# The rounded values of an 8-bit attention block: made by GpSimd in place of VectorE, stored by SyncE in place of GpSimd

## The chip, the cores and the metric

One core of a Trainium2 chip. The metric is the device time of one execution, in microseconds (us), as the median of the runs shown. The engines are TensorE (PE, matmul; PEld its weight loads), VectorE (DVE), ScalarE (ACT), GpSimd (POOL) and SyncE (SP, which here only issues DMAs).

## The reference

A two-layer vision model over 128 images of 64x64: 16 tokens an image (T = 2048), 192 features, 12 heads of 16. The first layer has an attention with relative positions and a routed feed-forward. The second has the attention below, in which everything is rounded to 8-bit numbers by one scale for a whole tensor, and then a feed-forward with 8 experts, 2 of them for each token. The change lies in the second attention:

```python
def fake_quant(x, bits=8):
    qmax = 2.0 ** (bits - 1) - 1.0
    scale = jnp.maximum(jnp.max(jnp.abs(x)) / qmax, 1e-08)
    q = jnp.clip(jnp.round(x / scale), -qmax - 1.0, qmax) * scale
    return x + jax.lax.stop_gradient(q - x)

qkv = fake_quant(x) @ fake_quant(w_qkv) + b_qkv
q, k, v = ...                                   # per image, 12 heads, 16 tokens of 16
attn = jnp.einsum('bhnd,bhmd->bhnm', fake_quant(q), fake_quant(k)) * hd ** (-0.5)
attn = fake_quant(jax.nn.softmax(attn, axis=-1))
out = jnp.einsum('bhnm,bhmd->bhnd', attn, fake_quant(v))
out = fake_quant(out) @ fake_quant(w_proj) + b_proj
```

## The kernel before

One program for five engines, written out by hand as blocks. Each block gives every engine a list of instructions in a fixed order, with semaphore waits between engines; a block ends in a barrier of all engines. The tokens are 16 tiles of 128 (NT), taken in 8 pairs (PAIRS). A rounded number is kept as a bfloat16 integer: adding and subtracting ROUND = 1.5 * 2^23 rounds it, and the scales are multiplied in later.

The block before the score stage (L1137) makes queries, keys and values (`vall`, float32) and ends with a maximum over all tokens: GpSimd's partition_all_reduce at L1182, and from it the scales `qi` on VectorE. In the same block GpSimd adds a bias to 16 tiles (L1180).

The block at L1277 has the score stage and, with no barrier between, the stage in which the values are weighed.

- **ScalarE**, per pair: round the keys (L1370, L1374), round the queries and set them apart (L1378, L1383); three pairs later the exponential (L1387).
- **VectorE**, per pair, in this order: `total` of pair n-4 (L1313), `shift` of pair n-2 (the maximum L1305, its subtraction L1308), `values` of pair n (L1320 scales and adds ROUND, L1324 subtracts it and clips, into one of two buffers `pair16`, which the trace names v and scores), and `keys` of pair n (two L1331: keys times a mask of heads, for TensorE). After the eighth pair it takes the minimum of the sums (L1338, L1341) and waits for GpSimd's all-reduce of it (L1295) to make the shares (L885 to L1346).
- **TensorE**: 32 small matmuls a pair (L1361), as soon as the keys of the pair are ready.
- **GpSimd**: four stores a pair (L1292, 24 KB each) of the rounded values to a scratch tensor in HBM, in an order by key; they wait for `v5`, VectorE's count of finished pairs. Then the all-reduce.
- **SyncE**: six loads a pair (L1274, 16 KB each), which read the scratch tensor back as blocks on a diagonal. They wait for the four stores of their pair. There are places for 7 pairs (PLACES); the eighth pair's loads wait in the second stage until the first place is free.

In the second stage VectorE divides (L1408) and rounds (L1414), pair after pair, into the same two buffers `pair16`. Its first L1408 therefore waits for all 32 stores of the values, and for the scale that follows the all-reduce. TensorE turns the shares (L1448) and multiplies them with the values (L1461); SyncE then loads the weights of the experts (L1113).

Of the kernel before, what the change touches and what calls it, by code (L numbers as in the profile page):

```python
# [19 lines left out]
ALU = mybir.AluOpType  # L20
# [13 lines left out]
E = 192  # L34
EH = E // 2
# [15 lines left out]
QMAX = 127.0  # L51
ROUND = 1.5 * 2.0 ** 23


def ds(start, size):
    return bass.ds(start, size)


def wait(eng, semaphore, count):

    if isinstance(count, int) and count <= 0:
        return
    eng.wait_ge(semaphore, count)
# [39 lines left out]
def unrolled(n, stages):  # L103

    for s in range(n + max(lag for _, lag in stages)):
        for stage, lag in stages:
            if 0 <= s - lag < n:
                stage(s - lag)


def tower(nc, a, out):
    ctx = ExitStack()
    with ctx:
        def sb(name, shape, dt=F32):
            return ctx.enter_context(nc.sbuf_tensor(name, shape, dt))
# [5 lines left out]
        def sem(name):  # L121
            return ctx.enter_context(nc.semaphore(name))
# [70 lines left out]
        xn = sb("xn", [P, 2, E])  # L193
# [23 lines left out]
        qi = sb("qi", [P, 8])  # L217
# [18 lines left out]
        vall = sT[:, 0:NT * E].rearrange("p (n e) -> p n e", n=NT)  # L236
# [34 lines left out]
        v_scr16 = nc.dram_tensor("v_scratch16", [S, 2 * NT, IPT, EH], BF16, kind="Internal").ap()  # L271

        def by_key(scratch, t, u, g):

            return scratch[:, ds(2 * t + 2 * g - u, 1), :, :].rearrange("j x b e -> (x b) j e")

        def on_diagonal(scratch, n, m):

            return scratch[:, 4 * n:4 * n + 4, :, m * D:(m + 1) * D].rearrange("j x b d -> j (x b) d")
# [192 lines left out]
        PAIRS = S // 2  # L472
# [419 lines left out]
        WQ_, WP_, X_, Q_, K_, V_, P_, O_ = range(8)  # L892
# [238 lines left out]
        PLACES = len(places16)  # L1131
# [5 lines left out]
        with nc.Block() as block:  # L1137
# [106 lines left out]
        qr5, q5, kr5, k5, vr5, v5, s_ps5, maxed5, low5, exp5, sum5, inv5, am5, pr5, sc5 = (sem(n) for n in (  # L1244
            "qr5", "q5", "kr5", "k5", "vr5", "v5", "s_ps5", "maxed5", "low5", "exp5", "sum5", "inv5", "am5", "pr5",
            "sc5"))
        k_ready = [sem(f"k_ready{u}") for u in range(2)]
        counted = sem("counted")
        v_stored16 = [sem(f"v_stored16_{u}") for u in range(2)]
# [9 lines left out]
        pair16 = [v16[:, :, :].rearrange("p u e -> p (u e)"), x16[:, 0, 0:2 * E]]  # L1259
# [12 lines left out]
        def load_v16(sp, n):  # L1272
            for m in range(HG):
                sp.dma_start(v_slots16[n % PLACES][m * S:(m + 1) * S, :, m * D:(m + 1) * D], on_diagonal(v_scr16, n, m))\  # L1274
                    .then_inc(v_ready16[n], 16)

        with nc.Block() as block:  # L1277
            @block.sync
            def _(sp):
                sp.wait_ge(zeroed, 16 * (PLACES - 2))  # L1280
                for n in range(PLACES):
                    sp.wait_ge(v_stored16[n % 2], 64 * (n // 2 + 1))
                    load_v16(sp, n)

            @block.gpsimd
            def _(pool):
                for n in range(PAIRS):
                    pool.wait_ge(v5, n + 1)
                    for k in range(2):
                        t = 2 * n + k  # L1290
                        for g in range(2):
                            pool.dma_start(by_key(v_scr16, t, k, g), pair16[n % 2][:, k * E + g * EH:k * E + (g + 1) * EH])\  # L1292
                                .then_inc(v_stored16[n % 2], 16)
                pool.wait_ge(am5, 2)
                nc.gpsimd.partition_all_reduce(peaks[:, P_:P_ + 1], peak[:, P_:P_ + 1], P, RMAX).then_inc(pr5, 1)  # L1295

            @block.vector
            def _(dve):
# [15 lines left out]
                                            by_head(e_all[:, 2 * n:2 * n + 2, :].rearrange("p t e -> p (t e)")),  # L1314
                                            AX.X, ALU.add).then_inc(sum5, 1)

                def values(n):
                    xn_pair = xn[:, :, :].rearrange("p u e -> p (u e)")
                    wait(dve, v5, n)
                    nc.vector.tensor_scalar(xn_pair, vall[:, 2 * n:2 * n + 2, :].rearrange("p t e -> p (t e)"),  # L1320
                                            qi[:, V_:V_ + 1], ROUND, ALU.mult, ALU.add).then_inc(vr5, 1)
                    dve.wait_ge(vr5, n + 1)
                    wait(dve, v_stored16[n % 2], 64 * (n // 2))
                    nc.vector.tensor_scalar(pair16[n % 2], xn_pair, ROUND, QMAX, ALU.subtract, ALU.min).then_inc(v5, 1)  # L1324

                def keys(n):
                    dve.wait_ge(k5, n + 1)
                    wait(dve, s_ps5, n - 1)
                    shape = [EH, 2 * IPT, HG, S]
                    for g in range(2):  # L1330
                        nc.vector.tensor_tensor(  # L1331
                            kbd16[:, n % 2, g, :, :].rearrange("p b (m j) -> p b m j", m=HG),
                            k16[:, n % 2, g, :].rearrange("p (b j) -> p b j", j=S).unsqueeze(2).broadcast_to(shape),
                            kmask16[:, :, :].unsqueeze(1).broadcast_to(shape), ALU.mult).then_inc(k_ready[n % 2], 1)

                unrolled(PAIRS, [(total, 4), (shift, 2), (values, 0), (keys, 0)])
                dve.wait_ge(sum5, PAIRS)
                nc.vector.tensor_reduce(small[:, 0, 0:1], sums.rearrange("p t m -> p (t m)"), AX.X, ALU.min)\  # L1338
                    .then_inc(am5, 1)
# [631 lines left out]
```

## Time and profile before

| | |
|---|---|
| median of 3 runs | 761.43 us (761.07 to 763.29) |
| the profiled execution: its time | 762.38 us |
| its span | 760.7 us |
| busy, share of the span | PE 84%, PEld 61%, DVE 55%, ACT 34%, POOL 24% |
| mean granted clock of TensorE | 0.848 |
| score stage | 426.3 to 463.3 us |

The span runs from the first instruction to the last; the time of the execution holds what lies around it too. The shares of busy time are averages over stages that differ in what limits them. The score stage is 37 us of 760.7, and the rows below are of it, with some from other stages where they show an instruction of a kind that the change adds.

### The profile page before, as it was taken

How to read it: one execution, taken by the hardware profiler on the slowest of the kernel's cores; microseconds unless marked ns; L12 is line 12 of the kernel's file. 1: busy time of each engine (PE TensorE's matmuls, PEld its weight loads, DVE VectorE, ACT ScalarE, POOL GpSimd, SP SyncE). 2: the span in 40 equal slices, each digit the busy share in tenths (PEclk: the TensorE clock that was granted, in tenths of full speed). 3: DMA queues.
4: the chain of work that ended last, by engine and by line, in shares of the span. 5: the costliest groups of instructions: out<-in, count | busy, mean ns of one | idle time of the engine just before them, and what ended most of it. 6: DMA issues, size and time to landing. Idle time of an engine off the chain costs nothing. (4 is left out here: it accounts for less than half of the span.)

```text
span 760.7 us, 14554 instructions
## 1 busy us (share of the span) xinstructions
PE 640.1 (84%) x4576; PEld 464.7 (61%) x4576; DVE 418.5 (55%) x1098; ACT 259.4 (34%) x644; POOL 184.6 (24%) x218
## 2 busy tenths in 40 slices
PE   6699998949988999999948316586799999999991
PEld 6589997948864555555524214473377777777771
DVE  0156665147847666565568898687544444444440
ACT  0123333414541111111237785541133434344440
POOL 3012121042223000000004450000334454455422
PEclk9799999558989999999965555555799999999997
DMA  9833221245002000000032153897112322332223
GB/s 290 153 94 96 88 82 22 47 119 75 8 1 33 1 1 0 1 0 1 0 90 67 21 51 56 201 276 233 51 27 49 51 43 47 51 48 42 49 22 99
DMA packets 94520, 51.09 MB, mean 67 GB/s; under 512 B 68117, under 2 KB 86710, under 8 KB 94422
## 3 DMA queue, kind: packets, MB, share of 16 engines
q1 hardware_dynamic: 81058, 36.47, 20.4%
q0 software_dynamic: 10048, 11.51, 8.7%
q10 hardware_dynamic: 3348, 2.28, 1.3%
q8 instruction: 35, 0.57, 0.3%
q14 instruction: 31, 0.25, 0.1%
HBM read 35.52 MB, written 13.31 MB: 64 GB/s over the span
## 5 line engine op out<-in xcount | busy, mean ns | idle before, releaser
L1871 POOL DMA_INDIRECT sums_of<-xn,token_i x39 | 61.8, 1584 | 99.9 <-ACT xn L1849 94.4
L1780 PE MATMUL bank<-weights,big 128*128 x468 | 82.7, 327 | 1.4 <-ACT big L1840 1.4
L1026 DVE SCALAR_TENSOR_TENSOR h<-bank,comb,h 128x192 f32<-128x192 f32 x144 | 50.4, 411 | 56.1 <-PE bank L940 56.1
L1780 PEld LDWEIGHTS bank<-weights,big 128*128 128x128 f32 x468 | 75.1, 190 | 2.2 <-issue 2.2
L927 PE MATMUL bank<-xnT,weights 128*128 128x512 f32 x144 | 69.8, 608 | 0.5 <-PEq L490 0.5
L968 ACT ACTIVATE qks<-bank 128x512 f32<-128x512 f32 x36 | 21.5, 597 | 131.3 <-PE bank L931 127.6
L940 PEld LDWEIGHTS bank<-weights,qks 128*128 128x128 f32 x288 | 47.0, 194 | 28.9 <-issue 19.0
L940 PE MATMUL bank<-weights,qks 128*128 128x192 f32 x288 | 57.7, 345 | 2.6 <-DVE h L1026 2.6
L1755 PE MATMUL bank<-qks,big 128*128 x156 | 57.0, 488 | 0.7 <-ACT big L1826 0.6
L1864 POOL DMA_INDIRECT xnT<-x_rows,token_i x39 | 38.2, 980 | 74.4 <-DVE token_i L1630 62.8
L1840 ACT ACTIVATE big<-bank,b1c 128x128 f32<-128x128 f32 x117 | 34.4, 365 | 46.7 <-PE bank L1769 46.7
L1641 DVE COPY big<-bank 128x384 f32<-128x384 f32 x39 | 21.8, 558 | 42.9 <-PE bank L1760 42.9
L1649 DVE TENSOR_SCALAR big<-bank,b1c 128x128 f32<-128x128 f32 x117 | 33.9, 345 | 20.2 <-PE bank L1769 20.0
L509 POOL DMA_DIRECT2D v_scratch<-vt x32 | 19.3, 604 | 101.3 <-DVE vt L608 101.2
L1658 DVE TENSOR_TENSOR big<-bank,xload 128x192 f32<-128x192 f32 x39 | 14.0, 358 | 50.9 <-PE bank L1780 50.9
L931 PE MATMUL bank<-xnT,weights 64*128 64x512 f32 x144 | 40.7, 641 | 0.0
L927 PEld LDWEIGHTS bank<-xnT,weights 128*128 128x128 f32 x144 | 27.0, 196 | 20.1 <-issue 20.1
L1832 ACT ACTIVATE big<-bank 128x384 f32<-128x384 f32 x39 | 19.1, 490 | 58.6 <-PE bank L1760 58.6
L527 PE MATMUL bank<-wtok,xload 128*128 128x192 f32 x192 | 35.4, 337 | 3.1 <-PEq L362 3.1
L1760 PE MATMUL bank<-qks,big 64*128 64x384 f32 x156 | 35.7, 535 | 0.0
L527 PEld LDWEIGHTS bank<-wtok,xload 128*128 128x128 f32 x192 | 33.3, 198 | 3.3 <-issue 3.3
L1755 PEld LDWEIGHTS bank<-qks,big 128*128 128x128 f32 x156 | 26.6, 191 | 11.6 <-issue 1.3
(290 smaller groups left out, 1190.4 us busy)
## 6 DMA issues: line engine op xcount, KB each, us to landing
xload<-in_x SPq DMA_DIRECT2D x16, 384.0 KB, 3.2
weights<-in_L_ffn_W SPq DMA_DIRECT2D x8, 576.0 KB, 7.2
big<-in_L_tok_proj_weight SPq DMA_DIRECT2D x4, 576.0 KB, 8.1
weights<-vbd SPq DMA_DIRECT2D x4, 576.0 KB, 8.0
qks<-in_L_ffn_W SPq DMA_DIRECT2D x4, 576.0 KB, 5.3
qks<-in_L_ffn_W SPq DMA_DIRECT2D x12, 192.0 KB, 5.8
v_scratch<-vt POOLq DMA_DIRECT2D x32, 48.0 KB, 2.1
pos_scratch<-big SPq DMA_DIRECT2D x8, 192.0 KB, 1.9
```

The costliest lines, as they stand in the source:

```text
L527: mm = nc.tensor.matmul(bank[u][:, 0:E], xload[:, u, k * P:(k + 1) * P], wtok[:, k, :], start=(k == 0), stop=(k == KC - 1))
L927: nc.tensor.matmul(bank[2 * (e % 3) + w][:, :], w13a[:, w, e, :], xnT_p[:, w, cols], start=True, stop=False)
L931: mm = nc.tensor.matmul(bank[2 * (e % 3) + w][:, :], w13b[rows, e, :], xnT_p[rows, 1 - w, cols], start=False, stop=True)
L940: mm = nc.tensor.matmul(bank[6 + k // 2][:, (k % 2) * E:(k % 2 + 1) * E], hidden0[:, e % 3, k * P:(k + 1) * P], w2[:, e, :], start=True, s ...
L1026: nc.vector.scalar_tensor_tensor(tile, bank[6 + k // 2][:, (k % 2) * E:(k % 2 + 1) * E], comb[:, ds(blk * TPB + k, 1), e:e + 1].rearrange( ...
L1649: nc.vector.tensor_scalar(hiddenT[:, u, FH + c * P:FH + (c + 1) * P], bank[3][:, c * P:(c + 1) * P], b1c[:, ds(expert, 1), FC // 2 + c:FC ...
L1755: nc.tensor.matmul(bank[r][:, 0:FH], xsT[:, u, 0, :], w1_main[:, ds(expert, 1), r * FH:(r + 1) * FH].rearrange("p a f -> p (a f)"), start= ...
L1760: nc.tensor.matmul(bank[r][:, 0:FH], xsT[rows, u, 1, :], rest_now[rows, u, :], start=False, stop=True).then_inc(up9, 1)
L1780: mm = nc.tensor.matmul(bank[6 + u][:, 0:E], hiddenT[:, u, c * P:(c + 1) * P], w2_all[:, ds(expert, 1), c, :].rearrange("p a n -> p (a n)" ...
L1840: nc.scalar.activation(hiddenT[:, u, c * P:(c + 1) * P], bank[2][:, c * P:(c + 1) * P], ACT.Relu, bias=b1c[:, ds(expert, 1), c:c + 1].rear ...
L1864: pool.indirect_dma_start(out=xs[:, t % XS, :], out_offset=None, in_=x_rows, in_offset=bass.IndirectOffsetOnAxis(ap=token_i[:, t:t + 1], a ...
L1871: pool.indirect_dma_start(out=sums_of, out_offset=bass.IndirectOffsetOnAxis(ap=token_i[:, t:t + 1], axis=0), in_=xn[:, t % 2, :], in_offse ...
```

## The change

The two instructions of `values` go from VectorE's list to GpSimd's, unchanged in shape, with the waits that they had. The 32 stores go from GpSimd's list to SyncE's, where the four stores of pair n stand ahead of the six loads of pair n-1. Buffers and semaphores stay.

```diff
--- before.py
+++ after.py
@@ -1278,19 +1278,28 @@
             @block.sync
             def _(sp):
                 sp.wait_ge(zeroed, 16 * (PLACES - 2))
-                for n in range(PLACES):
-                    sp.wait_ge(v_stored16[n % 2], 64 * (n // 2 + 1))
-                    load_v16(sp, n)
+                for n in range(PAIRS + 1):
+                    if n < PAIRS:
+                        sp.wait_ge(v5, n + 1)
+                        for k in range(2):
+                            for g in range(2):
+                                sp.dma_start(by_key(v_scr16, 2 * n + k, k, g),
+                                             pair16[n % 2][:, k * E + g * EH:k * E + (g + 1) * EH])\
+                                    .then_inc(v_stored16[n % 2], 16)
+                    if 1 <= n <= PLACES:
+                        sp.wait_ge(v_stored16[(n - 1) % 2], 64 * ((n - 1) // 2 + 1))
+                        load_v16(sp, n - 1)
 
             @block.gpsimd
             def _(pool):
                 for n in range(PAIRS):
-                    pool.wait_ge(v5, n + 1)
-                    for k in range(2):
-                        t = 2 * n + k
-                        for g in range(2):
-                            pool.dma_start(by_key(v_scr16, t, k, g), pair16[n % 2][:, k * E + g * EH:k * E + (g + 1) * EH])\
-                                .then_inc(v_stored16[n % 2], 16)
+                    xn_pair = xn[:, :, :].rearrange("p u e -> p (u e)")
+                    wait(pool, v5, n)
+                    nc.gpsimd.tensor_scalar(xn_pair, vall[:, 2 * n:2 * n + 2, :].rearrange("p t e -> p (t e)"),
+                                            qi[:, V_:V_ + 1], ROUND, ALU.mult, ALU.add).then_inc(vr5, 1)
+                    pool.wait_ge(vr5, n + 1)
+                    wait(pool, v_stored16[n % 2], 64 * (n // 2))
+                    nc.gpsimd.tensor_scalar(pair16[n % 2], xn_pair, ROUND, QMAX, ALU.subtract, ALU.min).then_inc(v5, 1)
                 pool.wait_ge(am5, 2)
                 nc.gpsimd.partition_all_reduce(peaks[:, P_:P_ + 1], peak[:, P_:P_ + 1], P, RMAX).then_inc(pr5, 1)
 
@@ -1313,15 +1322,6 @@
                     nc.vector.tensor_reduce(sums[:, 2 * n:2 * n + 2, :].rearrange("p t m -> p (t m)"),
                                             by_head(e_all[:, 2 * n:2 * n + 2, :].rearrange("p t e -> p (t e)")),
                                             AX.X, ALU.add).then_inc(sum5, 1)
-
-                def values(n):
-                    xn_pair = xn[:, :, :].rearrange("p u e -> p (u e)")
-                    wait(dve, v5, n)
-                    nc.vector.tensor_scalar(xn_pair, vall[:, 2 * n:2 * n + 2, :].rearrange("p t e -> p (t e)"),
-                                            qi[:, V_:V_ + 1], ROUND, ALU.mult, ALU.add).then_inc(vr5, 1)
-                    dve.wait_ge(vr5, n + 1)
-                    wait(dve, v_stored16[n % 2], 64 * (n // 2))
-                    nc.vector.tensor_scalar(pair16[n % 2], xn_pair, ROUND, QMAX, ALU.subtract, ALU.min).then_inc(v5, 1)
 
                 def keys(n):
                     dve.wait_ge(k5, n + 1)
@@ -1333,7 +1333,7 @@
                             k16[:, n % 2, g, :].rearrange("p (b j) -> p b j", j=S).unsqueeze(2).broadcast_to(shape),
                             kmask16[:, :, :].unsqueeze(1).broadcast_to(shape), ALU.mult).then_inc(k_ready[n % 2], 1)
 
-                unrolled(PAIRS, [(total, 4), (shift, 2), (values, 0), (keys, 0)])
+                unrolled(PAIRS, [(total, 4), (shift, 2), (keys, 0)])
                 dve.wait_ge(sum5, PAIRS)
                 nc.vector.tensor_reduce(small[:, 0, 0:1], sums.rearrange("p t m -> p (t m)"), AX.X, ALU.min)\
                     .then_inc(am5, 1)
```

The instructions of GpSimd around the start of the block, as the two programs have them (`v` and `scores` are the two buffers, `v5` counts pairs of rounded values). Before:

```order
L1182 ISA
L1182 ISA peaks<-peak 128x3 [waits am4]
L1137 UNCONDITIONAL_BRANCH
L1285 UNCONDITIONAL_BRANCH [waits barrier_Pool_Activation_PE_DVE_SP_gather]
L1292 DMA v_scratch<-v 8x16x96 [waits v5]
L1292 DMA v_scratch<-v 8x16x96 x3
L1292 DMA v_scratch<-scores 8x16x96 [waits v5]
L1292 DMA v_scratch<-scores 8x16x96 x3
```

After:

```order
L1182 ISA peaks<-peak 128x3 [waits am4]
L1137 UNCONDITIONAL_BRANCH
L1293 UNCONDITIONAL_BRANCH [waits barrier_Pool_Activation_PE_DVE_SP_gather]
L1298 ISA
L1298 TENSOR_SCALAR xn<-qks,qi 128x384
L1302 TENSOR_SCALAR v<-xn 128x384 [waits vr5]
L1298 TENSOR_SCALAR xn<-qks,qi 128x384 [waits v5]
L1302 TENSOR_SCALAR scores<-xn 128x384 [waits vr5]
```

Four DMA issues a pair have become two arithmetic instructions a pair, and an ISA instruction, which the code does not name, stands ahead of the first of them. The end of that list, up to the all-reduce that waits for VectorE's minimum (`am5`):

```order
L1298 TENSOR_SCALAR xn<-qks,qi 128x384 [waits v5]
L1302 TENSOR_SCALAR v<-xn 128x384 [waits v_stored16_0,vr5]
L1298 TENSOR_SCALAR xn<-qks,qi 128x384 [waits v5]
L1302 TENSOR_SCALAR scores<-xn 128x384 [waits v_stored16_1,vr5]
L1304 ISA
L1304 ISA peaks<-peak 128x1 [waits am5]
```

A second such instruction stands between the last value and the all-reduce; before, the stores were followed by the all-reduce alone. SyncE's list from the start of the block, before (DMAs to `v_scratch` are stores, those from it loads):

```order
L1278 UNCONDITIONAL_BRANCH [waits barrier_Pool_Activation_PE_DVE_SP_release]
L1274 DMA vbd<-v_scratch 16x32x16 [waits v_stored16_0,zeroed]
L1274 DMA vbd<-v_scratch 16x32x16 x5
L1274 DMA vbd<-v_scratch 16x32x16 [waits v_stored16_1]
L1274 DMA vbd<-v_scratch 16x32x16 x5
L1274 DMA weights<-v_scratch 16x32x16 [waits v_stored16_0]
L1274 DMA weights<-v_scratch 16x32x16 x5
```

After:

```order
L1278 UNCONDITIONAL_BRANCH [waits barrier_Pool_Activation_PE_DVE_SP_release]
L1286 DMA v_scratch<-v 8x16x96 [waits v5,zeroed]
L1286 DMA v_scratch<-v 8x16x96 x3
L1286 DMA v_scratch<-scores 8x16x96 [waits v5]
L1286 DMA v_scratch<-scores 8x16x96 x3
L1274 DMA vbd<-v_scratch 16x32x16 [waits v_stored16_0]
L1274 DMA vbd<-v_scratch 16x32x16 x5
L1286 DMA v_scratch<-v 8x16x96 [waits v5]
L1286 DMA v_scratch<-v 8x16x96 x3
L1274 DMA vbd<-v_scratch 16x32x16 [waits v_stored16_1]
L1274 DMA vbd<-v_scratch 16x32x16 x5
```

Each six loads now stand behind the four stores of the next pair, in one queue of 32 stores and 42 loads.

## Rows read from the trace of the kernel before

**Rows 1.** Stretch: busy us of PE, PEld, DVE, ACT, POOL; clock; DMA share; GB/s
```profile
442.00:450.00 8.00, 1.66 (x64) 1.30 (x64) 7.86 (x15) 7.84 (x12) 4.70 (x8) 0.50 0.52 48
```

**Rows 2.** Timeline of VectorE: start us, us, instruction, idle before
```profile
441.86 0.41 DVE L1320 TENSOR_SCALAR xn<-qks,qi 128x384 f32<-128x384 f32 x1
...
442.58 1.82 DVE L1331 TENSOR_TENSOR weights<-xnT,pkbd 96x1536 bf16<-96x1536 bf16 x2
...
446.55 1.81 DVE L1331 TENSOR_TENSOR weights<-xnT,pkbd 96x1536 bf16<-96x1536 bf16 x2
...
454.50 1.81 DVE L1331 TENSOR_TENSOR weights<-xnT,pkbd 96x1536 bf16<-96x1536 bf16 x2
...
462.45 0.15 DVE L885 TENSOR_SCALAR qs<-peaks 128x1 f32<-128x1 f32 x1
...
463.31 0.56 DVE L1408 TENSOR_TENSOR xload<-big,vt 128x384 f32<-128x384 f32 x1
```

**Rows 3.** Timeline of ScalarE, the score stage
```profile
426.32 0.81 ACT L1370 ACTIVATE st<-qks,rounding,qi 96x512 f32<-96x512 f32 x1 [3.42 <-PEq L1137]
...
440.44 0.80 ACT L1370 ACTIVATE st<-qks,rounding,qi 96x512 f32<-96x512 f32 x1
...
443.87 0.80 ACT L1370 ACTIVATE xt<-qks,rounding,qi 96x512 f32<-96x512 f32 x1
...
451.55 0.72 ACT L1374 ACTIVATE xnT<-xt,rounding 96x512 bf16<-96x512 f32 x1
```

**Rows 4.** Timeline of GpSimd, end of the score stage
```profile
454.87 2.36 POOL L1292 DMA_DIRECT2D v_scratch<-scores  x4 [1.62 <-DVE scores L1324]
461.27 0.37 POOL L1295 PARTITION_ALL_REDUCE peaks<-peak  x1 [4.03 <-DVE peak L1341]
```

**Rows 5.** Line L1292, GpSimd's stores: ns min/median/max, first and last start us
```profile
L1292 POOL DMA_DIRECT2D v_scratch<-v x16: 594/594/820, 427.5 to 452.7; - x16
...
DMA to landing us min/median/max: 1.9/2.3/3.6
```

**Rows 6.** Lines L1180 and L1182, and two rows of the timeline there
```profile
L1180 POOLq MODIFY_POOL_CONFIG  x2: 11/11/11, 391.7 to 391.8; - x2
L1182 POOLq MODIFY_POOL_CONFIG  x2: 8/8/8, 408.0 to 408.1; - x2
...
391.66 5.55 SPq L1175 DMA_DIRECT2D weights<-vbd  x4
...
398.92 3.36 POOL L1180 TENSOR_TENSOR h<-h,bproj 128x192 f32<-128x192 f32 x6 [8.31 <-issue]
```

**Rows 7.** Line L661 of GpSimd, and a memset of 3072 elements
```profile
L661 POOL TENSOR_SCALAR sdevs<-meanvars x16: 221/222/439, 176.4 to 219.2; 128x1 f32<-128x1 f32 x16
...
L914 POOL MEMSET weights<- 96x3072 f32 x1 | 2.6, 2649 | 0.0
```

**Rows 8.** Line L1144 of VectorE: from 399 us (beside L1180), and from 409
```profile
L1144 DVE TENSOR_SCALAR scores<-xn x6: 285/564/728, 398.9 to 407.7; 128x192 bf16<-128x192 f32 x6
...
L1144 DVE TENSOR_SCALAR scores<-xn x4: 260/260/261, 409.7 to 414.7; 128x192 bf16<-128x192 f32 x4
```

**Rows 9.** SyncE: timeline; then lines L1274 and L630 (ns min/median/max)
```profile
455.01 3.19 SPq L1274 DMA_DIRECT2D xnT<-v_scratch  x6
466.65 4.20 SPq L1274 DMA_DIRECT2D vbd<-v_scratch  x6
...
493.92 2.26 SPq L1113 DMA_DIRECT2D qks<-in_L_ffn_W  x4
...
L1274 SPq DMA_DIRECT2D vbd<-v_scratch x4: 499/566/1541, 432.6 to 435.4; - x4
L1274 SPq DMA_DIRECT2D weights<-v_scratch x24: 303/487/1419, 439.1 to 454.5; - x24
L1274 SPq DMA_DIRECT2D vbd<-v_scratch x18: 303/487/1733, 431.7 to 470.4; - x18
...
L630 SPq DMA_DIRECT2D qks<-v_scratch x36: 312/486/1487, 133.6 to 189.9; - x36
```

## The prediction, made before the changed kernel ran

> **What bounds the kernel now.** I read the table of stretches first [rows 1]. In the score stage, 426.3 to 463.3 us, VectorE (DVE) is busy 7.86 us of the 8 in its middle, ScalarE 7.84, GpSimd 4.70, TensorE 1.66; the clock is granted at 0.50 (1.2 GHz), its lower level, so it cannot fall. The timeline of DVE then shows the cycle [rows 2]: pair 4 starts its key products at 442.58 and pair 5 at 446.55, 3.97 us later. The two value instructions take 0.72 of this (441.86 to 442.58). The timeline of ScalarE shows the runner-up [rows 3]: it goes from one instruction to the next, and its cycle is 3.43 us (440.44 to 443.87). DVE's last key products start at 454.50 although ScalarE has the last keys rounded at 452.27 (451.55 + 0.72): **2.23 us is all that the stage can win** from an emptier DVE, since the tail after them (softmax of the last pairs, minimum, all-reduce) is unchanged.
>
> The stage ends for DVE at 463.31, with the first L1408 [rows 2]. That instruction waits for two things: the scale, which comes by way of GpSimd's all-reduce at 461.27 [rows 4], and the landing of all 32 stores of the values, since it is about to overwrite the two buffers which they read. Today the last four stores are issued from 454.87, in 2.36 us [rows 4], and land 2.3 us later [rows 5], at about 459.5, so that this second wait is over 3.8 us before it counts. It has no more slack than that, and both things that the change does are put in front of it.
>
> **What is taken away.** Sixteen DVE instructions, 0.72 us a pair or 5.8 in all, of which 2.23 could reach the end, as said. Also 32 stores of some 0.59 us each on GpSimd's queue [rows 5], which nobody waits for: worth nothing.
>
> **What is added on GpSimd, before its first value.** The program's rows show an instruction ahead of the first L1298 that is not in the code: a switch of the code that GpSimd has loaded (MODIFY_POOL_CONFIG in the trace), as there is wherever the queue goes from the all-reduce to arithmetic or back. The kernel has one ahead of L1180 and one ahead of L1182 [rows 6]. The second is hidden in a long wait; the first is issued at 391.7 to 391.8, with the block (SyncE's first DMA starts at 391.66), and the first addition starts at 398.92, idle for "issue". That is 7.1 us. The block of the score stage starts at 426.32 [rows 3], so that the first value instruction starts at 433.5. The Trainium skill (GPSIMD Engine Reference, 2.1 Instruction dispatch) puts the first call of freshly loaded code at about 6 us (5.95). By that the sum below would be 1.2 us less; the trace has a duration of its own, and the difference may lie in the DMA traffic beside it.
>
> **The value instruction on GpSimd** is not in the trace; it makes 128x384 from one tensor with two operations. From below: 0.22 for a 128x1 tensor_scalar plus 384 elements at the rate of a memset (2.66 us for 3072, 0.87 ns each), 0.55 us. From above: the additions of L1180, 3.36 us for six of 192 elements or 2.9 ns an element, 1.12 us. I take 0.8, in the middle: one input as the lower row, but arithmetic as the upper [rows 6, 7]. A pair is two in a chain, with 0.1 us between them. DVE's key products run beside them, and here the two engines get in each other's way: L1144 of DVE takes 0.26 us alone and 0.56 (up to 0.73) while L1180 runs [rows 8]. I add 0.3 for the first pair: v5 reaches 1 at 433.5 + 1.6 + 0.1 + 0.3 = **435.5**. For DVE the same collision, 0.3 to 0.5 us on each of 16 key products, is 5 to 8 us; the all-reduce that follows its chain would come at 461.3 - 2.2 + 8 = 467 at most, well before the waits below. So I cost it at nothing; without that cover it would be the bound.
>
> **What is added on SyncE.** Its queue now holds, per pair, four stores and six loads in turn, as the program's rows show; a load of pair n-1 stands behind the stores of pair n. The loads show the price of an issue [rows 9]: back to back six take 3.19 us, 0.53 each; only the first after a pause is short (0.30 to 0.35, some 0.40 to the next start). Nothing says that a store is cheaper: the loads of L630, twice as large, have the same median of 0.49. Ten issues are 5.3 us a pair, more than DVE's 3.97 and more than GpSimd's two instructions: **SyncE becomes the bound of the stage**. Ahead of the last of the 32 stores stand 31 stores and 36 loads: 67 x 0.53 = 35.5 us. Besides, three of 48 loads took 1.42, 1.54 and 1.73 us instead of 0.49, for no reason that I can see; they lie 15 to 18 us apart (2 of them in 36 us), or one in 16 (4 in 68). I take three, 3.2 us. Bounds for an issue: from below 0.40 for the stores, as for a first one; from above 0.56, as in the four loads of L1113, 2.26 us. I take 0.53, from the queue's own loads.
>
> **The sum.** The last store is issued at 435.5 + 35.5 + 3.2 = 474.2 and lands 2.3 us later, at 476.5. The other wait of L1408 now has a second code switch in front of its all-reduce. GpSimd's last value waits for the stores of pair 5 (48th in the queue): 435.5 + 47 x 0.53 + 2 x 1.07 = 462.5, landed 464.8, written 465.7; switch 7.1, all-reduce 0.37, then the 0.86 us from 462.45 to 463.31 in which DVE makes the shares: 474.1. So the stores decide, by 2.4 us. L1408 moves from 463.31 to 476.5, **+13.2 us**. What comes behind keeps its distance: the six loads of the seventh pair are issued by 478 and wanted six pairs after L1408, and SyncE's next loads wait for the first result (466.65 today, 3.3 after L1408), then 479.8 [rows 9]. The profiled execution took 762.38 us (span 760.7); it would take 775.6. The median of the runs is 0.95 lower, 761.43, and I forecast **774.6**. Range of this case: low end with value instructions of 0.55 and no collision (434.7), stores at 0.40 and no long issue, 468.5 for the stores and 467.8 for the scale, +5.2 or 766.6; high end with instructions of 1.12 and twice the collision (436.4 to 436.7), issues of 0.56 and three long ones, 479.7, +16.4 or 777.8.
>
> **Rivals.**
> *Issue is cheap, and the kernel gets faster.* If SyncE's queue is no obstacle, the stage is left with ScalarE's cycle, and wins its 2.23 us: 759.2. The point from which it decides is on SyncE's queue: 435.5 + 67 c + 2.3 stays under 463.3 only for c up to 0.38 us. For it: first issues of 0.30 to 0.35. Against: 0.53 in every group of back-to-back loads. The Trainium skill (DMA: Bandwidth & Descriptors, "Issuing engines are not separate DMA queues") speaks for this rival: where a DMA is issued changes only the sequencer's own time, which it calls usually small. Here 68 of them stand in one queue, and I give the rival 4%.
> *No code switch is paid*, as if the change's GpSimd instructions were in what is loaded. Then the first pair is there at 428.4, and L1408 at 469.4: +6.1, 767.5. Against: L1180's idle 8.31 us. 7%.
> *GpSimd is the bound.* An instruction there may take far more, with DVE's key products (0.95 us, two a pair) in its way. The chain 433.5 + 16 p + 7.1 + 1.3 passes 476.5 for p over 2.16 us; at 2.5 it ends at 481.9, +18.6, 780.0. Against: nothing of such size in rows 6 and 7. 8%.
> The rest, 81%, is the forecast.
>
> **How the numbers follow.** 774.6 is the likeliest case. The range 767 to 779 takes in most of its bounds and the second rival; out of it stay the first and third and the tail of low ends, under 20%. A measurement can tell 0.3%, 2.3 us, from nothing: the first rival is just at that edge, so faster 0.03, same 0.02, slower 0.95.
>
> **What would show it.** Right: GpSimd's first L1298 at about 433.5 behind an idle "issue" of some 8 us; instructions of 0.55 to 1.1 us there; SyncE issuing without a pause from about 435.5 to 478, pairs 5.3 us apart; DVE and TensorE done with the scores by 465 and then idle for 10 us or more; the first L1408 at 476 to 477, released by a DMA. Wrong: L1408 released by GpSimd's all-reduce with SyncE idle between pairs (then GpSimd is the bound), stores of 0.3 to 0.4 us, or key products that stretch to 2 us each, which would make DVE late itself.

## The result, and the profile after

The changed kernel takes **772.7 us** (median of 5 runs, 772.21 to 776.45); the kernel before, in the same session, 761.43 (5 runs, 759.55 to 763.29). The medians differ by 11.3 us. The ratio, which is taken over all runs, is 1.0155, 95% interval [1.0136, 1.0174], or 11.8 us (10.4 to 13.2); run again beside other kernels the change gave 1.0161 [1.014, 1.0182]. The prediction was 774.6 us, 1.9 above the measured median, with a range of 767 to 779.

The profiled execution took 776.45 us (span 774.8), 3.7 above its median. Executions differ by 2 to 4 us in all, partly before and behind the stage, so the readings below are taken from the start of the block (the first rounding of queries on ScalarE, L1370: 426.32 before, 425.63 after):

| us | before | after |
|---|---|---|
| first store issued, after the block's start | 1.14 | 10.15 |
| first L1408, after the block's start | 36.99 | 51.75 |
| L1408 to the next block's first instruction on ScalarE (L1794) | 17.19 | 15.29 |
| whole block | 54.18 | 67.04 |

The block is 12.9 us longer: 14.8 us more to L1408, and 1.9 us less behind it. The first stretch of the next table answers to [rows 1], the second is the time in which the kernel now waits. The columns are busy us of PE, PEld, DVE, ACT and POOL with their instructions, then clock, DMA share and GB/s.

```profile
442.00:450.00 8.00, 1.66 (x64) 1.29 (x64) 7.76 (x12) 7.84 (x13) 6.53 (x5) 0.50 0.37 32
465.00:475.90 10.90, 0.00 (x0) 0.00 (x0) 0.76 (x4) 0.00 (x0) 1.87 (x2) 0.50 0.40 34
```

VectorE is no emptier in the middle (7.76 us of 8, before 7.86): it now runs at ScalarE's pace, 3.42 us a pair (the key products of 444.77 and 448.19 below) in place of 3.97, and its idle waits are short. Then comes the price: in 10.9 us TensorE and ScalarE do nothing and VectorE 0.76 us. The clock stays at its lower level in both stretches, as before.

GpSimd's timeline after, start us, us, instruction, idle before:

```profile
432.93 0.57 POOL L1298 TENSOR_SCALAR xn<-qks,qi 128x384 f32<-128x384 f32 x1 [8.25 <-issue]
433.59 2.10 POOL L1302 TENSOR_SCALAR v<-xn 128x384 bf16<-128x384 f32 x1
...
438.05 2.07 POOL L1298 TENSOR_SCALAR xn<-qks,qi 128x384 f32<-128x384 f32 x1
...
454.97 1.49 POOL L1302 TENSOR_SCALAR scores<-xn 128x384 bf16<-128x384 f32 x1 [4.17 <-DMA v_scratch<-scores]
...
466.19 1.49 POOL L1302 TENSOR_SCALAR scores<-xn 128x384 bf16<-128x384 f32 x1 [3.44 <-DMA v_scratch<-scores]
473.78 0.38 POOL L1304 PARTITION_ALL_REDUCE peaks<-peak  x1 [6.10 <-issue]
```

And the changes of code ahead of its first value and of its all-reduce (lines L1298 and L1304: ns, first and last start us):

```profile
L1298 POOLq MODIFY_POOL_CONFIG  x2: 11/11/11, 425.7 to 425.7; - x2
```

Line L1304 there:

```profile
L1304 POOLq MODIFY_POOL_CONFIG  x2: 11/11/11, 468.0 to 468.0; - x2
```

The first change is issued with the block, at 425.7, and the first value starts 7.2 us later. The second follows the last value (466.19 + 1.49 = 467.68), is issued at 468.0, and the all-reduce starts 5.8 us later. In between GpSimd waits for stores (4.17, 3.43 and, in the row of 466.19, 3.44 us), so that it is not the bound. SyncE's timeline after (L1286 stores, L1274 loads), then the line of its stores (ns min/median/max):

```profile
435.78 2.57 SPq L1286 DMA_DIRECT2D v_scratch<-v  x4
...
446.69 4.30 SPq L1274 DMA_DIRECT2D vbd<-v_scratch  x6
...
453.50 3.10 SPq L1274 DMA_DIRECT2D weights<-v_scratch  x6
456.64 2.42 SPq L1286 DMA_DIRECT2D v_scratch<-v  x4
459.11 3.10 SPq L1274 DMA_DIRECT2D weights<-v_scratch  x6
...
473.48 2.42 SPq L1286 DMA_DIRECT2D v_scratch<-scores  x4
475.94 3.10 SPq L1274 DMA_DIRECT2D xnT<-v_scratch  x6
```

Line L1286 there:

```profile
L1286 SPq DMA_DIRECT2D v_scratch<-scores x16: 570/571/577, 438.4 to 475.3; - x16
```

Each row of that timeline, shown or not, begins 0.04 to 0.05 us after the last one ended, from 435.78 to 479.04: the queue never pauses. Pairs follow each other every 5.61 us (453.50 to 459.11). VectorE's timeline after answers to [rows 2]:

```profile
433.07 2.41 DVE L1331 TENSOR_TENSOR weights<-xnT,pkbd 96x1536 bf16<-96x1536 bf16 x2
...
444.77 1.82 DVE L1331 TENSOR_TENSOR weights<-xnT,pkbd 96x1536 bf16<-96x1536 bf16 x2
...
448.19 2.15 DVE L1331 TENSOR_TENSOR weights<-xnT,pkbd 96x1536 bf16<-96x1536 bf16 x2
...
458.37 1.33 DVE L1342 RECIPROCAL vt<-vt 128x192 f32<-128x192 f32 x1
474.26 0.15 DVE L885 TENSOR_SCALAR qs<-peaks 128x1 f32<-128x1 f32 x1 [14.56 <-POOL peaks L1304]
...
477.38 0.56 DVE L1408 TENSOR_TENSOR xload<-big,vt 128x384 f32<-128x384 f32 x1 [2.29 <-DMA v_scratch<-scores]
```

Its chain up to the minimum ends at 458.3, 32.7 us after the block's start, where it was 34.8 before (L1342 starts at 461.08). The gain is 2.0 us, and it is lost in 14.56 us of waiting for GpSimd. L1408 then waits once more, 2.29 us, for the stores.

The last view shows what the prediction had not looked at: the end of the block (line L1277), before and after, and the first instruction of the next one on ScalarE.

```profile
L1277 POOLq DRAIN  x1: 3097/3097/3097, 477.1 to 477.1; - x1
L1277 DVEq DRAIN  x1: 365/365/365, 478.0 to 478.0; - x1
```

The timeline of ScalarE there:

```profile
480.50 0.71 ACT L1794 ACTIVATE xload<-xnT,rounding,small 128x384 f32<-128x384 f32 x1 [2.92 <-PEq L1277]
```

The same two views after:

```profile
L1277 POOLq DRAIN  x1: 482/482/482, 491.2 to 491.2; - x1
L1277 DVEq DRAIN  x1: 367/367/367, 492.1 to 492.1; - x1
```

The timeline of ScalarE there:

```profile
492.67 0.71 ACT L1794 ACTIVATE xload<-xnT,rounding,small 128x384 f32<-128x384 f32 x1 [1.03 <-PEq L1277]
```

At its end a block drains each engine. Before, GpSimd's DRAIN takes 3.10 us (477.1 to 480.2) and is the last to end; after, 0.48 us, and VectorE's (492.1 to 492.5) is the last. That this is where the 1.9 us come from, the drain experiment below shows.

### The profile page after: what moved, and what is told of

It is laid out like the page before. It is cut to its first block and busy times, and to the rows that moved or that the text cites. A ratio compares the mean times of both kernels' runs of the same rounds, so it can differ in the third digit from the quotient of the medians.

```text
span 774.8 us, 14558 instructions
## 1 busy us (share of the span) xinstructions
PE 640.9 (83%) x4576; PEld 463.5 (60%) x4576; DVE 413.9 (53%) x1082; ACT 259.7 (34%) x644; POOL 187.4 (24%) x202
```

## The experiments

The theory after the result has four parts: (a) SyncE's queue sets L1408; (b) the late start is GpSimd's change of code; (c) a second change of code stands close behind; (d) GpSimd's DRAIN costs 0.08 us for each DMA that it issued, and is paid at the block's end. Rivals: the values on GpSimd are themselves too slow, so that the stores hardly matter; or the order of SyncE's queue, not its length, is at fault. All runs are given with their L1408 and whole block, counted from the block's start as above (54.18 us before).

### Only the stores moved

`values` stays on VectorE; SyncE has the list of the change.

```diff
+                for n in range(PAIRS + 1):
+                    if n < PAIRS:
+                        sp.wait_ge(v5, n + 1)
...
+                    if 1 <= n <= PLACES:
...
+                        load_v16(sp, n - 1)
...
-                            pool.dma_start(by_key(v_scr16, t, k, g), pair16[n % 2][:, k * E + g * EH:k * E + (g + 1) * EH])\
```

> The values stay on VectorE, only the 32 stores go to SyncE. Queue theory (the 68 issues on SyncE up to the last store set the end of the score stage, with 0.61 us a store and 0.525 a load as the changed kernel shows): the first store 1 us after the block starts, the last one 31 x 0.61 + 36 x 0.525 + two long issues = 40 us later, landed at 43 us; the first L1408 (37.0 us after the block's first ScalarE instruction in the kernel before, 51.8 in the changed one) at 43, released by a DMA, and the kernel 6 us slower than before. GpSimd theory (its code switches and slow instructions set the end, SyncE's queue only follows them): 37 us and no difference, since GpSimd then has nothing but the all-reduce.

Measured: 766.71 us, ratio 1.0066 [1.0045, 1.0086]; L1408 (here L1409) at 43.8 us, block 59.05. Rows of SyncE's and VectorE's timelines:

```profile
454.48 2.42 SPq L1286 DMA_DIRECT2D v_scratch<-scores  x4
...
460.08 2.42 SPq L1286 DMA_DIRECT2D v_scratch<-v  x4
```

The timeline of VectorE there:

```profile
458.35 0.36 DVE L1325 TENSOR_SCALAR scores<-xn 128x384 bf16<-128x384 f32 x1 [1.62 <-DMA v_scratch<-scores]
...
469.60 0.56 DVE L1409 TENSOR_TENSOR xload<-big,vt 128x384 f32<-128x384 f32 x1 [2.18 <-DMA v_scratch<-scores]
```

The pairs follow each other every 5.60 us (454.48 to 460.08), as in the change, and VectorE waits for stores in its own value instructions and at the end. So the queue alone costs 6.8 us at L1408 and 4.9 in the block. In the change the first store is issued 9.2 us later than here (10.15 against 0.93 us), and L1408 comes 8.0 us later; the other 1.2 us are in this run's own queue, a pause of 0.7 us behind the first stores and slow issues of 2.0 us in all against 1.4. (a) and (b) add up.

### Only the values moved

The two instructions are GpSimd's, and so are the stores, as before.

```diff
+                    nc.gpsimd.tensor_scalar(pair16[n % 2], xn_pair, ROUND, QMAX, ALU.subtract, ALU.min).then_inc(v5, 1)
+                    pool.wait_ge(v5, n + 1)
...
+                            pool.dma_start(by_key(v_scr16, 2 * n + k, k, g),
```

> The values go to GpSimd and the stores stay there, four behind each pair. Queue theory: SyncE is no longer the bound, but GpSimd is: switch 7.2, then a pair 2.2 us plus four stores of 0.59 = 4.6 us, 5.1 with the collisions with VectorE, eight pairs 41 us, switch 5.8, all-reduce and shares 1.1: the first L1408 at 55 us after the block's start, released by the all-reduce, the kernel 16 to 19 us slower than before, more than the change itself. If instead SyncE's queue were the only cost and a code switch were hidden, it would be at 43 us or earlier.

Measured: 782.1 us, ratio 1.0273 [1.0256, 1.0291]; L1408 at 56.6 us, block 73.75. GpSimd's timeline, one pair and the all-reduce, and VectorE's wait:

```profile
460.34 0.59 POOL L1290 TENSOR_SCALAR xn<-qks,qi 128x384 f32<-128x384 f32 x1
461.02 1.49 POOL L1294 TENSOR_SCALAR scores<-xn 128x384 bf16<-128x384 f32 x1
462.81 2.44 POOL L1298 DMA_DIRECT2D v_scratch<-scores  x4 [0.29 <-POOL scores L1294]
465.28 0.59 POOL L1290 TENSOR_SCALAR xn<-qks,qi 128x384 f32<-128x384 f32 x1
...
481.16 0.38 POOL L1302 PARTITION_ALL_REDUCE peaks<-peak  x1 [6.04 <-issue]
```

The timeline of VectorE there:

```profile
481.64 0.15 DVE L885 TENSOR_SCALAR qs<-peaks 128x1 f32<-128x1 f32 x1 [21.68 <-POOL peaks L1302]
```

That is later than the 55 us, and dearer than the 16 to 19 us, that were expected. Alone this half of the change is the dearer one. A pair takes GpSimd 4.94 us (460.34 to 465.28), over half of it the four stores, and the second change of code follows all of it: VectorE waits 21.68 us. Giving the stores to SyncE as well takes 9 us off this (ratio 1.0273 to 1.0155).

### Only the changes of code

The kernel before, with an addition of one number on GpSimd at the start of the block, whose result nobody uses.

```diff
+                nc.gpsimd.tensor_scalar(idle_sum, idle_one, 1.0, 1.0, ALU.mult, ALU.add)
                 for n in range(PAIRS):
                     pool.wait_ge(v5, n + 1)
```

> The kernel before, plus one GpSimd tensor_scalar of 128x1 ahead of the first store, on tensors that nobody uses: it forces both code switches and nothing else. Queue theory with the switches as a cost of their own: the first store waits until 7.5 us after the block's start, its landing at 12 holds VectorE's third pair of values (7.3 us before) for 4 to 5 us, the all-reduce comes behind the last store and a switch of 5.8 us: first L1408 at 41 to 43 us, the kernel 4 to 6 us slower than before. If switches are free when nothing waits (hidden by the slack of 3.8 us of the stores), less than 1 us.

Measured: 765.22 us, ratio 1.0067 [1.0044, 1.009]; L1408 at 41.15 us, block 58.34. GpSimd's timeline:

```profile
430.67 0.18 POOL L1289 TENSOR_SCALAR idle_sum<-idle_one 128x1 f32<-128x1 f32 x1 [7.93 <-issue]
430.82 2.60 POOL L1295 DMA_DIRECT2D v_scratch<-v  x4
...
463.51 0.38 POOL L1298 PARTITION_ALL_REDUCE peaks<-peak  x1 [6.11 <-issue]
```

An instruction of 0.18 us costs 4.2 us in the block. The first change of code holds the stores back until 430.82, 7.1 us after the block's start at 423.71, which makes VectorE's chain 2.8 us later (its last sum starts 36.5 us after the start, before 33.7); the second makes VectorE wait 1.41 us more. So (b) and (c) hold without any value on GpSimd.

### The queue shortened, and reordered

First, the change with the stores of the odd pairs issued by GpSimd (`for k in range(2 if n % 2 == 0 else 0)` in SyncE's list, and behind `v5` in GpSimd's `if n % 2`):

> The changed kernel, but the four stores of each odd pair are issued by GpSimd and only those of even pairs by SyncE. Queue theory: SyncE has 16 issues less (9.8 us), GpSimd 16 more (9.4). GpSimd is then the bound: 7.2 + eight pairs of 2.2 + 9.4 + 4 for collisions = 38 to 39 us, switch 5.8, all-reduce and shares 1.1: first L1408 at 45 to 46 us after the block's start in place of 51.8, released by the all-reduce; 5 to 6 us faster than the changed kernel in the profiled executions, 5 to 9 slower than before. If the stores on SyncE cost nothing, it is no faster than the changed kernel.

Measured: 770.46 us, ratio 1.0124 [1.0102, 1.0145]; L1408 at 47.0 us (45 to 46 expected), block 62.88. In the block that is 4.2 us less than the change; the interval of the whole time overlaps the change's a little. Then, the change with all 32 stores ahead of the first load in SyncE's queue:

```diff
+                for n in range(PAIRS):
+                    sp.wait_ge(v5, n + 1)
...
+                for n in range(PLACES):
+                    sp.wait_ge(v_stored16[n % 2], 64 * (n // 2 + 1))
+                    load_v16(sp, n)
```

> The changed kernel with SyncE's queue in another order: all 32 stores first, then the 42 loads. If only the place of the last store in the queue matters, its landing and GpSimd's last value come earlier and the first L1408 is at 41 us after the block's start (51.8 in the changed kernel), the kernel 4 us slower than before. Queue theory in full (74 issues are 42 us of SyncE's time, whatever their order): L1408 at 41, but the loads start at 36 and pair n is there at 41.7 + 3.15 n, where the weighing of the pairs wants one each 1.35 us; TensorE waits for the loads instead, the last pair is weighed at 64 us (48.4 before), and the kernel is no faster than the changed one: 14 to 16 us slower than before.

Measured: 777.57 us, ratio 1.0195 [1.0168, 1.0221]; L1408 at 39.6 us, block 69.61. The split run's timeline of GpSimd:

```profile
463.71 2.43 POOL L1307 DMA_DIRECT2D v_scratch<-scores  x4 [0.29 <-POOL scores L1302]
472.13 0.38 POOL L1311 PARTITION_ALL_REDUCE peaks<-peak  x1 [5.98 <-issue]
```

With the stores first, GpSimd's timeline:

```profile
457.15 1.49 POOL L1301 TENSOR_SCALAR scores<-xn 128x384 bf16<-128x384 f32 x1
464.90 0.38 POOL L1303 PARTITION_ALL_REDUCE peaks<-peak  x1 [6.25 <-issue]
```

SyncE's timeline there:

```profile
461.31 6.27 SPq L1274 DMA_DIRECT2D vbd<-v_scratch  x12
```

The timeline of TensorE there:

```profile
477.86 0.83 PE L1460 MATMUL bank<-weights,apart 96*32 96x96 bf16 x32 [2.63 <-DMA weights<-v_scratch]
```

The split takes 4.8 us off L1408 and no more, since the second change of code is now last: the all-reduce starts 6 us after GpSimd's last store. With the stores first L1408 comes 12 us earlier than in the change, and the block ends 2.6 us later all the same: TensorE now waits for the loads, 1.48 to 2.63 us for each pair from the third to the seventh. The order of the queue decides who waits; its length (74 issues of 0.52 to 0.62 us) decides how long. That speaks against the second rival, and the same run answers the first: with the stores ahead of the loads GpSimd has its last value done at 458.64, 32.0 us after the block's start, in place of 42.05 in the change. So GpSimd's own work was not what held the change back. But L1408 is still 2.6 us later than before (39.6 against 36.99), now by GpSimd's values and the second change of code. With a free queue the change would still have lost up to L1408.

### Values shared between the engines

Can the 2 us of VectorE be had at all? In the first version GpSimd rounds pairs 4 to 7 only, and issues the stores of 1, 4 and 5; SyncE issues the stores of 0, 2, 3, 6, 7 between its loads. In the second GpSimd rounds 4, 5 and 6 and stores 1, 4, 6, and SyncE's loads come earlier in its list. In both an idle addition brings the first change of code to the start of the block. The lines below are of the second version.

```diff
+                store_v16(pool, 1)
+                rounded(4)
+                store_v16(pool, 4)
+                rounded(5)
...
+                    if n in (4, 5, 6):
+                        return
```

> The values of pairs 0 to 3 on VectorE, where it waits for ScalarE's keys anyway, those of pairs 4 to 7 on GpSimd behind an early code switch; the stores of pairs 1, 4 and 5 on GpSimd, the others on SyncE; a semaphore for each pair. Queue theory: neither queue is full (62 issues on SyncE, 34 us, the last store by 28 us after the block's start), GpSimd's last value at 25 to 27, second switch over at 31 to 33, when the all-reduce is due at 32.7. The win that the change aimed at is then to be had: first L1408 at 35 to 36 us after the block's start (37.0 before), the kernel 1 to 2 us faster than before, 0.1 to 0.3%. If GpSimd at work in the score stage costs by its mere presence (collisions with the key products), it is as slow as before or slower by a few us.

Measured: 765.08 us, ratio 1.005 [1.0032, 1.0067]: a miss, 1 to 2 us faster was expected. L1408 came at 37.25 us, 0.3 later than before, with 6.15 us of code change ahead of the all-reduce, and the block took 57.73. Timelines of SyncE and VectorE:

```profile
456.62 11.04 SPq L1283 DMA_DIRECT2D weights<-v_scratch  x18
467.71 4.35 SPq L1283 DMA_DIRECT2D xnT<-v_scratch  x6
```

The timeline of VectorE there:

```profile
479.33 0.55 DVE L880 TENSOR_REDUCE stats<-xnT 128x1 f32<-128x384 f32 x1 [2.96 <-ACT xnT L1506]
```

I had counted the queue up to L1408 only. The loads of the places 3 to 5 stand behind the stores of pairs 6 and 7, those of place 6 start at 467.71, and VectorE, behind ScalarE and TensorE, waits 2.99 and 2.96 us for the last two pairs.

> e6_shared with what its trace showed mended: GpSimd rounds pairs 4, 5 and 6 only (pair 7 goes back to VectorE), so that its second code switch starts 3 to 4 us earlier; and SyncE issues the loads of pairs 2 and 3 ahead of the stores it still waits for, so that it is not idle while the loads of pairs 6 and 7 get late (5.9 us of waiting in e6_shared). Queue theory: GpSimd's last store issued by 26 us after the block's start, switch over at 32 to 33, first L1408 at 35.5 to 36 us (37.0 before, 37.25 in e6_shared), the last two pairs within 2 us of their time: the kernel between 1.5 us faster and 0.5 us slower than before. If it is slower by 1 us or more, the win of 2.23 us that VectorE's emptier list allows is not to be had with GpSimd in this stage.

Measured: 761.11 us beside 761.86, ratio 0.9998 [0.9982, 1.0014]; L1408 at 35.4 us, the earliest of all, and the block 54.22, as before: the last pair still waits 3.54 us for its loads, over the 2 us expected, where it waited 0.24 before; half of that is hidden, since GpSimd's DRAIN is short here too (next section). So 1.6 us of VectorE's work can be won at L1408, and is given back before the block ends, within 20 us.

The change itself, run again beside these two:

> The changed kernel once more, on the same chip as the two above, for a second trace and a closer interval: 11 us slower than before by the medians; the score stage 51 to 52 us long if what the first trace shows is the rule, 48 to 49 if that execution (3.7 us above the median) had more than its share in this stage.

Measured: 773.69 us, ratio 1.0161 [1.014, 1.0182]; L1408 at 51.6 us, block 66.90.

### The drain

The runs had shown GpSimd's DRAIN at 0.47 us with no DMA of its own in the block (only the stores moved), 1.47 with 12 (both shared versions), 1.80 with 16 (split) and 3.10 with 32: 0.47 and 0.082 for each. The all-reduce ahead of it, some 0.35 us, lies in the 0.47: in the kernel before, the DRAIN's record starts at 477.1 and the all-reduce at 477.19. Two other blocks of the kernel before fit in with a price for each DMA and not for its bytes: one with 32 stores of 48 KB, twice as large, and the last one with 78 indirect DMAs.

```profile
L490 POOLq DRAIN  x1: 3319/3319/3319, 219.4 to 219.4; - x1
```

Line L1507 there:

```profile
L1507 POOLq DRAIN  x1: 8196/8196/8196, 750.0 to 750.0; - x1
```

The first takes 3.32 us; the second 8.20, of which 6.4 us, 0.082 for each, lie behind GpSimd's last DMA, which is issued until 751.8. What the drain does with each DMA no run shows. The experiment is the kernel before with a drain where nobody waits for it:

```diff
                 nc.gpsimd.partition_all_reduce(peaks[:, P_:P_ + 1], peak[:, P_:P_ + 1], P, RMAX).then_inc(pr5, 1)
+                nc.gpsimd.drain()
```

> The kernel before with one more instruction: GpSimd drains its queue right behind the score stage's all-reduce, where nothing waits for it, before the block's last part. Theory (the drain at a block's end takes 0.47 us and 0.08 us more for each DMA that GpSimd has issued since the last drain): the added drain takes about 3.1 us in the shadow of other work, the one at the block's end falls from 3.10 to about 0.5 us, the next block's first matmul comes at 52.3 us after the block's start in place of 54.2, and the kernel is 1.9 us faster (ratio about 0.9975). Rival (the drain's time belongs to the block's end, whatever was drained before): the late drain stays at 3.1 us and the time is that of before.

Measured: 759.83 us (12 runs) beside 762.11 (20 runs), ratio 0.9975 [0.9962, 0.9987]; L1408 at 37.0 us, block 52.28. The added instruction, the drain at the block's end, and ScalarE's first instruction of the next block:

```profile
L1296 POOLq DRAIN  x1: 3129/3129/3129, 460.8 to 460.8; - x1
```

Line L1277 there:

```profile
L1277 POOLq DRAIN  x1: 466/466/466, 476.7 to 476.7; - x1
```

The timeline of ScalarE there:

```profile
478.16 0.71 ACT L1795 ACTIVATE xload<-xnT,rounding,small 128x384 f32<-128x384 f32 x1 [1.02 <-PEq L1277]
```

The long drain has moved to 460.8, beside the second stage; the late one is short, and the kernel is 1.9 us faster in the block, with nothing else changed. That the drain is paid at the block's end, and can be paid earlier, is shown. The gain is 1.9 and not 3.10 - 0.47 = 2.6 us because VectorE's drain is then the last; in the kernel before it ended at 478.4 (478.0 + 0.37), 1.8 us ahead of GpSimd's.

The last run takes the shared version, this drain, and the stores of pairs 0 and 1 on GpSimd ahead of its change of code, in place of the idle addition.

> The shared version e8 without its idle instruction: GpSimd still computes the values of some pairs in the middle, but also issues the stores of the first two pairs before it changes to arithmetic, so that SyncE has four stores fewer per pair moved, and the early drain of e9. Theory (SyncE's queue sets the end, 0.61 us a store, 0.53 us a load, and the drain sets the next block's start): the first normalisation step at 35 to 36 us after the block's start, the next block at 51.8 to 52.5 us, the kernel about 2 us faster than before (ratio 0.9965 to 0.998). If VectorE's chain or GpSimd's two changes of code set the end of such a split, the first normalisation step stays at 37 us or later and the ratio is that of e9 or above.

Measured: 758.61 us (9 runs), ratio to before 0.9962 [0.9947, 0.9976]; L1408 at 36.6 us, block 51.87. Timelines of GpSimd and ScalarE:

```profile
459.58 0.38 POOL L1316 PARTITION_ALL_REDUCE peaks<-peak  x1 [5.90 <-issue]
```

The timeline of ScalarE there:

```profile
476.22 0.71 ACT L1819 ACTIVATE xload<-xnT,rounding,small 128x384 f32<-128x384 f32 x1 [1.03 <-PEq L1284]
```

The block came as expected, and the ratio just under the 0.9965 to 0.998; L1408 missed its 35 to 36 us, because the all-reduce waits 5.90 us for the second change of code behind GpSimd's last stores. It beats the kernel before, by 2.9 us by the ratio and 2.3 in the block. Against the early drain alone the block is 0.4 us shorter, which the two intervals don't tell apart; one line brought most of it. In this last run the early drain took 2.97 us for 16 DMAs, but it starts at 458.4, ahead of the all-reduce at 459.58, for which it waits; from there it takes 1.8 us, as in the split run.

## Why the prediction was right, and where it was off

The mechanism up to L1408 held: a queue that had slack was made the bound, and its last store decides when the next stage may begin. Step by step, from the block's start:

- **First code switch:** first value forecast 7.2 us after the block's start, measured 7.3. The experiment with the idle addition has it by itself. The Trainium skill (GPSIMD Engine Reference, 2.1 Instruction dispatch) has 5.95 us for the first call of freshly loaded code. The second switch, 5.8 us to the all-reduce, agrees with that, the first doesn't. The block's start is not the reason: the last run has this switch in the middle of the block, issued at 431.2, and its first value starts at 438.22, 7.0 us later. Why the two directions differ is open.
- **Value instruction:** 0.8 us forecast for each of the two, and they are not alike. L1298 (float32 out) takes 0.57 to 0.59 alone, the lower bound, and up to 2.07 beside VectorE's key products; L1302 (bfloat16 out) takes 1.49, and 2.10 in the first pair, beside them. The first pair took 2.76 us in place of the 2.0 forecast, the collision included, and the first store came at 10.15 us, not 9.2: **+1.0**.
- **Price of an issue:** loads 0.52 from start to start as taken, but stores 0.62 (2.47 for four, 456.64 to 459.11), over the upper bound of 0.56, which came from loads. 31 stores by 0.09 dearer and 36 loads by 0.01 cheaper: **+2.5**. The rows had a nearer price that the prediction did not take: GpSimd issued the same stores in 0.59 each [rows 5], which would have put in 1.9 of it.
- **Long issues:** three forecast (3.2 us), one found (the load group of 4.30 us, 1.2 over the others), with two groups slow by 0.15 and 0.24 at the start: **-1.7**. These three terms and the landing (2.1 to 2.3 us as forecast, -0.2) make 14.8 where 13.2 stood.
- **The second chain:** forecast 2.4 us ahead of the stores, measured 2.29. Both chains came some 1.6 us late. In this one the last value was written 2.7 us later than forecast (42.05 us after the block's start against 39.4), and the all-reduce began 6.1 us behind it in place of 7.1.
- **VectorE's side:** at most 2.23 us to win, 2.0 won, all of it under the new wait, as costed. The collision of 0.3 to 0.5 us on each key product came on few of them: their median is 0.951 us (before 0.946), and two pairs were slow, 2.41 and 2.15 us for two in place of 1.82, both beside an L1302. Beside an L1298 it was GpSimd's instruction that was stretched.
- **The step that failed:** the 32 stores taken from GpSimd, "which nobody waits for: worth nothing". Nobody waits for them at the time, but the block's end waits for GpSimd's DRAIN, which pays for them again: **-1.9 us**. The row of the next block's first instruction names PE's sequencer as what it waited for, and I had not looked into the parts of the block's end.

The sum by these is +14.8 - 1.9 = 12.9 us in the block, against 13.2 forecast; the whole execution grew by 11.3 (medians) to 11.8 (ratio), and where the remaining 1 us or so lies is open. That the total is within 0.3 us of the block is partly luck: 1.6 too little and 1.9 too much, and in the 1.6 the stores' price (+2.5) and the long issues (-1.7) cancel as well. Of the rivals, cheap issue and no switch fell at once. The one with GpSimd as the bound is excluded by GpSimd's waits for stores, and by the run with the stores first. The run with the values alone is near its 780.0 us, at 782.1, but for another reason: its pairs are long by the four stores, and not by slow value instructions. By the Trainium skill (DMA: Bandwidth & Descriptors, "Issuing engines are not separate DMA queues") the engine that issues changes only its own sequencer's time, usually small beside the DMA itself. Each issue is indeed small beside the 2.2 us to its landing; but 4 and 6 a pair in one queue are 5.6 us, more than the 3.42 us a pair of VectorE and ScalarE.

## What to carry to other kernels

Before a DMA is moved to another queue, add up all issues of that queue in the stage by their start-to-start time (here 0.52 us a load, 0.62 a store), up to the last wait of the next stage and not only of this one: an idle engine may have a full queue. If GpSimd alternates between the all-reduce and arithmetic, it pays for each direction, 6 to 7 us here, for an instruction of 128x1 as for one of 128x384. And work that nobody waits for may be waited for at the block's end: look at the drains there, and drain early where the engine is idle.

## What the runs showed of the hardware that I had not expected

- GpSimd's DRAIN takes 0.47 us (an all-reduce of 0.35 us just ahead of it included), and 0.082 for each DMA it has issued since the last drain (0, 12, 16 and 32 DMAs: 0.47, 1.47, 1.80, 3.10 us), though all had landed long before. With DMAs of twice the size it is 3.32 us for 32. A drain put in beforehand takes the cost with it (3.13 us, then 0.47).
- The change of GpSimd's code takes 6.9 to 7.2 us from MODIFY_POOL_CONFIG to the first arithmetic instruction, and 5.7 to 6.0 us back to the all-reduce, over all runs of this stage.
- A two-step tensor_scalar of 128x384 on GpSimd takes 0.57 us with multiply and add into float32, and 1.49 us with subtract and minimum into bfloat16; which of the two differences matters was not tried. On VectorE they are 0.41 and 0.36 us.
- Beside VectorE's key products in bfloat16 the first kind is stretched, up to 2.07 us in the change, while the products keep their 1.82 us for two. Where the second kind meets their start it is they that get longer, 2.15 and 2.41 us for two in place of 1.82, and once it too (2.10 us).
- From start to start an issue on SyncE takes 0.52 us for these loads of 16 KB and 0.62 for the stores of 24 KB, and 0.59 for the same stores on GpSimd. A few issues take 0.7 to 1.2 us more, for no reason that a trace shows.
